# Expert output constants kept in SBUF for all tiles, and prepared weights stored in 24 pieces

## The diff under test

`post` holds the three constants of all eight experts for the whole phase, loaded once (three loads of 512 KB). VectorE reads the tile's expert number into a register and indexes `post` with it. The prepared weights are stored as 24 pieces, piece n when output n+3 is done (`yo_done` at n+4).

```diff
--- before.py
+++ after.py
@@ -27,6 +27,7 @@
 XB = 4
 XG = 8
 LEAD = 11
+KEPT_FROM = 4
 XN_ACT = 3
 W2_DVE = 4
 INV_PART = 8
@@ -114,7 +115,7 @@
         W2 = sb("W2", [P, E * FC, D])
         wrc = sb("wrc", [P, E])
         br = sb("br", [P, E])
-        post = sb("post", [P, XG, 3, D])
+        post = sb("post", [P, 3, E * D])
 
         stats = sb("stats", [P, NT, 6])
         mv = sb("mv", [P, NT, 2])
@@ -210,7 +211,7 @@
         br_loaded = sem("br_loaded")
         w1_loaded = sem("w1_loaded")
         w2_loaded = sem("w2_loaded")
-        post_loaded = [sem(f"post_loaded{n}") for n in range(XG)]
+        post_loaded = sem("post_loaded")
         const = sem("const")
         chain_v = sem("chain_v")
         chain_p = sem("chain_p")
@@ -321,6 +322,10 @@
                 sp.dma_start(W1h[:, :], scratch["w1h"]).then_inc(w1_loaded, 16)
                 sp.dma_start(W1l[:, :], scratch["w1l"]).then_inc(w1_loaded, 16)
 
+            if not prepares:
+                sp.dma_start(post[:, 0, :], scratch["c2"].partition_broadcast(P)).then_inc(post_loaded, 16)
+            sp.dma_start(post[:, 1, :], w["g2"].rearrange("e d -> (e d)").partition_broadcast(P)).then_inc(post_loaded, 16)
+            sp.dma_start(post[:, 2, :], w["be2"].rearrange("e d -> (e d)").partition_broadcast(P)).then_inc(post_loaded, 16)
             dst = x_rows.rearrange("(t p) d -> p t d", p=P)
             for half in range(2):
                 sp.wait_ge(xh_done, half + 1)
@@ -337,26 +342,26 @@
                 sp.dma_start(meanb[:, :], scratch["mean"].partition_broadcast(P)).then_inc(mean_loaded, 16)
                 sp.wait_ge(c2_stored, 16)
 
-            def keep_weights():
+            if prepares:
+                sp.dma_start(post[:, 0, :], scratch["c2"].partition_broadcast(P)).then_inc(post_loaded, 16)
+
+            def keep_piece(n):
+                kind, e = divmod(n, E)
+                if kind < 2:
+                    part = slice(e * F, (e + 1) * F)
+                    sp.wait_ge((w1h_done, w1l_done)[kind], E)
+                    sp.dma_start(scratch[("w1h", "w1l")[kind]][:, part], (W1h, W1l)[kind][:, part]).then_inc(kept_stored, 16)
+                else:
+                    part = slice(e * FC * D, (e + 1) * FC * D)
+                    sp.wait_ge(w2c_done, 1)
+                    sp.dma_start(scratch["w2c"][:, part], W2[:, e * FC:(e + 1) * FC, :].rearrange("p j d -> p (j d)")).then_inc(kept_stored, 16)
+
+            if prepares:
                 sp.dma_start(scratch["wrc"], wrc[:, :]).then_inc(kept_stored, 16)
                 sp.dma_start(scratch["w1un"], w1un[:, :]).then_inc(kept_stored, 16)
-                sp.wait_ge(w1h_done, E)
-                sp.dma_start(scratch["w1h"], W1h[:, :]).then_inc(kept_stored, 16)
-                sp.wait_ge(w1l_done, E)
-                sp.dma_start(scratch["w1l"], W1l[:, :]).then_inc(kept_stored, 16)
-                sp.wait_ge(w2c_done, 1)
-                sp.dma_start(scratch["w2c"], W2[:, :, :].rearrange("p j d -> p (j d)")).then_inc(kept_stored, 16)
-
-            rows_of = [scratch["c2"], w["g2"].rearrange("e d -> (e d)"), w["be2"].rearrange("e d -> (e d)")]
-            sp.wait_ge(routed, 1)
-            for i in range(NS):
-                if i >= XG:
-                    sp.wait_ge(yo_done, i - XG + 1)
-                e = sp.value_load(eid[0:1, i:i + 1], min_val=0, max_val=E - 1)
-                for part in range(3):
-                    sp.dma_start(post[:, i % XG, part, :], rows_of[part][bass.ts(e, D)].partition_broadcast(P)).then_inc(post_loaded[i % XG], 16)
-                if prepares and i == XG - 1:
-                    keep_weights()
+                for n in range(3 * E):
+                    sp.wait_ge(yo_done, n + KEPT_FROM)
+                    keep_piece(n)
 
             for buf in range(XB):
                 sp.wait_ge(y_stored[buf], 16 * len(range(buf, NS, XB)))
@@ -365,7 +370,7 @@
                     src = y_rows[k * TOK:(k + 1) * TOK, :].rearrange("(t p) d -> p t d", p=P)
                     sp.dma_start(Yk[:, k, halves[half], :], src[:, halves[half], :]).then_inc(yk_loaded[half][k], 16)
             if prepares:
-                sp.wait_ge(kept_stored, 80)
+                sp.wait_ge(kept_stored, 16 * (2 + 3 * E))
             if x_out is not None:
                 dst = x_out.rearrange("b (t p) d -> p (b t) d", p=P)
                 for half in range(2):
@@ -869,7 +874,7 @@
                 if live(i - 6):
 
                     dve.scalar_tensor_tensor(out=yg[:, par, :], in0=y[:, v, :], scalar=mvp[:, v, 1, 0:1],
-                                             in1=post[:, (i - 6) % XG, 1, :], op0=ALU.subtract, op1=ALU.mult).then_inc(scaled, 1)
+                                             in1=post[:, 1, bass.ts(experts[0], D)], op0=ALU.subtract, op1=ALU.mult).then_inc(scaled, 1)
                 if live(i - 4):
                     dve.wait_ge(y_done, i - 3)
                     dve.bn_stats(stat2[:, par, :], y[:, u, :]).then_inc(measured, 1)
@@ -879,16 +884,18 @@
                     dve.wait_ge(rs_done, i - 1)
                     dve.wait_ge(scaled, i - 5)
                     dve.scalar_tensor_tensor(out=yo[:, v, :], in0=yg[:, par, :], scalar=rsp[:, v, 1:2],
-                                             in1=post[:, (i - 6) % XG, 2, :], op0=ALU.mult, op1=ALU.add).then_inc(yo_done, 1)
+                                             in1=post[:, 2, bass.ts(experts.pop(0), D)], op0=ALU.mult, op1=ALU.add).then_inc(yo_done, 1)
                 if live(i):
                     dve.wait_ge(h_done, i + 1)
                     dve.bn_stats(stat1[:, par, :], h[:, par, :]).then_inc(measured, 1)
                 if live(i - 2):
                     dve.wait_ge(y_ps, i - 1)
                     dve.wait_ge(rs_done, i - 1)
-                    dve.wait_ge(post_loaded[(i - 2) % XG], 48 * ((i - 2) // XG) + 48)
+                    experts.append(dve.value_load(eid[0:1, i - 2:i - 1], min_val=0, max_val=E - 1))
+                    if i - 2 == 0:
+                        dve.wait_ge(post_loaded, 48)
                     dve.scalar_tensor_tensor(out=z[:, par, :], in0=ps_y[par][:, 0:D], scalar=rsp[:, v, 0:1],
-                                             in1=post[:, (i - 2) % XG, 0, :], op0=ALU.mult, op1=ALU.add).then_inc(z_done, 1)
+                                             in1=post[:, 0, bass.ts(experts[-1], D)], op0=ALU.mult, op1=ALU.add).then_inc(z_done, 1)
                 if not static or live(i) or live(i - 4):
                     dve.wait_ge(measured, 2 * i - 2 if not static else min(i + 1, NS) + min(max(i - 3, 0), NS))
                     dve.nop(nofuse=True)
@@ -900,6 +907,7 @@
                 if aggregated:
                     aggregated[-1].then_inc(mv_done, 1)
 
+            experts = []
             for i in range(NS + 6):
                 step(i, i % XB)
```

## The program it belongs to

```python
x = x + 0.5 * ffn(layernorm(x))       # mixture of experts, 8 experts, top 2 of them
x = x + attention(layernorm(x))       # 16 heads of 64, causal, 2 x 1024 tokens
x = x + 0.5 * ffn(layernorm(x))       # the same expert weights again

def ffn(xt):                          # xt: 2048 x 128
    p = softmax(xt @ Wr + br); probs, idx = top_k(p, 2); probs /= probs.sum(-1)
    h = layernorm(relu(einsum('td,edf->etf', xt, W1) + b1)) * g1 + be1    # F = 512
    y = layernorm(relu(einsum('etf,efd->etd', h, W2) + b2)) * g2 + be2    # D = 128
    return einsum('te,etd->td', gate, y)   # gate: probs at the two chosen experts
```

## The kernel as it stood

| what | value |
|---|---|
| time, median of 3 (lowest, highest) | 925.88 us (925.3, 927.58) |
| the profiled execution: its own time, its span | 922.32 us, 920.6 us |
| mean granted TensorE clock | 0.898 of full speed |
| busy share of the span: PE, DVE, ACT, POOL | 77%, 68%, 71%, 62% |
| DMA in all | 120979 packets, 88.39 MB |
| loads of the constants (78 of each of three rows, 64 KB each) | 7.3, 8.7 and 11.4 us from issue to landing |
| stores of W1h, W1l (1 MB each) and W2 (2 MB), first expert layer | 17.6, 20.6 and 26.1 us to landing |
| gathers of the second layer, 39 | 9.7 us to landing |
| VectorE idle before z until constants landed, whole kernel | 45.4 us, 24 times |
| DMA share from 80 to 100 us; TensorE busy there | 0.89; 8.89 of 20 us |
| TensorE busy from 60 to 80 us | 18.99 of 20 us |

### Profiler output for the unedited kernel

The page is one execution under the profiler, slowest core; times in us unless marked ns, Lnnn a source line. Parts: engine busy times, 40 slices in busy tenths (PEclk is TensorE's granted clock), DMA queues, the critical chain, the costliest instruction groups (busy, mean ns, idle before and its releaser), DMA issues. The chain is left out here.

```text
span 920.6 us, 25272 instructions
## 1 busy us (share of the span) xinstructions
PE 713.0 (77%) x7181; PEld 498.1 (54%) x7181; DVE 628.7 (68%) x1947; ACT 650.6 (71%) x1251; POOL 569.8 (62%) x625
## 2 busy tenths in 40 slices
PE   6966588820298999999999999999998526977950
PEld 5444365520264666666666666666665524655740
DVE  6864455635688778788877888888784393654753
ACT  5474366621477999999999999999999414754751
POOL 2254355622321988888998888889889304655632
PEclk9988889975689999999999999999999656988995
DMA  8149768545230344343334434333431247465525
GB/s 267 40 86 209 85 107 104 97 58 137 79 80 9 74 105 86 87 97 79 86 80 103 91 82 101 80 80 80 102 80 36 78 175 69 100 110 95 104 75 148
DMA packets 120979, 88.39 MB, mean 96 GB/s; under 512 B 46803, under 2 KB 102547, under 8 KB 120150
## 3 DMA queue, kind: packets, MB, share of 16 engines
q1 hardware_dynamic: 115926, 77.41, 41.5%
q0 software_dynamic: 4992, 10.23, 3.6%
HBM read 36.84 MB, written 12.46 MB: 54 GB/s over the span
## 5 line engine op out<-in xcount | busy, mean ns | idle before, releaser
L1234 POOL TENSOR_TENSOR at_Pl<-at_Pf,at_Ph 128x512 f16<-128x512 f32 x288 | 332.0, 1160 | 49.2 <-ACT at_Ph L1315 45.9
L1308 ACT ACTIVATE at_Pf<-at_bank,lnscale,at_unscale 128x512 f32<-128x512 f32 x288 | 223.2, 775 | 16.0 <-POOL at_Pl L1234 4.1
L1315 ACT ACTIVATE at_Ph<-at_Pf 128x512 f16<-128x512 f32 x288 | 179.4, 623 | 0.0
L1659 DVE CUSTOM_DVE_ANT_0 at_mx_masked<-at_bank,maskrow 128x128 bf16<-128x128 f32 (+3 forms) x256 | 125.0, 489 | 44.5 <-PE at_bank L1449 40.4
L403 POOL DMA_INDIRECT y_rows<-f_yo,f_sca_u x78 | 76.6, 982 | 120.5 <-DVE f_yo L881 116.3
L1486 PE MATMUL at_bank<-at_V,at_Ph 128*128 (+1 forms) x1152 | 140.5, 193 | 3.2 <-POOL at_Pl L1234 3.2
L398 POOL DMA_INDIRECT f_xg<-x_rows,f_gat_u x78 | 82.6, 1060 | 94.0 <-DVE f_gat_u L823 70.8
L1488 PE MATMUL at_bank<-at_V,at_Ph 128*128 (+1 forms) x1152 | 137.5, 193 | 0.0
L1490 PE MATMUL at_bank<-at_V,at_Pl 128*128 (+1 forms) x1152 | 136.8, 195 | 0.0
L1463 PE MATMUL at_bank<-at_QQ,at_KK 128*128 128x512 f16 (+3 forms) x384 | 126.2, 329 | 8.4 <-ACT at_Pf L1308 7.5
L1486 PEld LDWEIGHTS at_bank<-at_V,at_Ph 128*128 128x128 f16 x1152 | 109.0, 98 | 25.7 <-issue 6.7
(11 more groups left out here) (271 smaller groups left out, 1589.6 us busy)
## 6 DMA issues: line engine op xcount, KB each, us to landing
at_KK<-at_KH SPq DMA_DIRECT2D x64, 128.0 KB, 2.4
f_post<-c_kept SPq DMA_DIRECT2D x78, 64.0 KB, 7.3
f_post<-in_L_ffn_g_dram SPq DMA_DIRECT2D x78, 64.0 KB, 8.7
f_post<-in_L_ffn_be_dram SPq DMA_DIRECT2D x78, 64.0 KB, 11.4
f_Yk<-y_rows SPq DMA_DIRECT2D x8, 512.0 KB, 6.1
at_QQ<-at_QH SPq DMA_DIRECT2D x32, 128.0 KB, 2.3
at_QQ<-at_QL SPq DMA_DIRECT2D x32, 128.0 KB, 2.4
at_QM<-at_QH SPq DMA_DIRECT2D x32, 128.0 KB, 2.3
```

Source lines behind the costliest of these rows:

```text
L1234: pool.tensor_tensor(Pl[:, (NC * s + t) % RP, :], Pf[:, t % RF, :], Ph[:, (NC * s + t) % RP, :], ALU.subtract).then_inc(pl_done, 1)
L1308: act.activation(Pf[:, t % RF, :], ps_st[(s + t) % RS][:, :], ACT.Exp, bias=c["lnscale"][:, 0:1], scale=unscale[:, 0:1]).then_inc(exp_done, 1)
L1315: act.activation(Ph[:, (NC * s + t) % RP, :], Pf[:, t % RF, :], ACT.Copy).then_inc(ph_done, 1)
L1659: dve.tensor_tensor_reduce(out=mx_masked[:, t % 2, 0:cols], in0=ps_mx[t % 2][:, 0:cols], in1=c["maskrow"][:, 512 - cols:512], scale=1.0, s ...
```

## Measured

The kernel now needs 6.5% less time.

| | before | after |
|---|---|---|
| time, median (lowest to highest), 4 runs each | 925.59 us (922.82 to 927.58) | 865.78 us (862.51 to 868.40) |
| the profiled execution: span | 920.6 us | 860.8 us |
| first z to last z, first expert loop | 136.3 us | 96.6 us |
| first z to last z, second expert loop | 118.2 us | 96.7 us |
| gathers, issue to landing, median, first and second loop | 8.8, 9.7 us | 3.2, 2.6 us |

The ratio of after to before is 0.9354, 95% interval 0.9312 to 0.9397: 59.8 us less. The predicted range began at 866 us, so the measured median lies just outside it, on the fast side.

What follows compares the result with a forecast made beforehand. TensorE's pace was taken to bound the loops, which transfers delayed. From 925.9 us, minus 43 for the loops and 3 for first gathers, plus 1 for whole-row loads and 2 for register loads, gave 883 us, range 866 to 902 us.

Steps and rivals of the forecast that it cites:

- TensorE's pace bounds a clean loop at 2.58 us a tile, 98 us for 38 steps.: Both expert loops: where nothing is late, one tile's down products start 2.58 us after the previous tile's; 38 steps need 98 us.
- The loops lose 38 and 20 us, mostly on transfers.: First and second expert loops, 136.3 and 118.2 us against 98 us: mostly waits for constants and gathered rows.
- 10 us of the first loop's loss and 5 us of the second's stay: Expert loops: 10 of 38 us and 5 of 20 us left unrecovered, so 28 + 15 = 43 us gained.
- The lump of stores no longer blocks the queue, in the slice from 80 to 100 us.: First expert loop: 4 MB of weights pass spread over some 70 us instead of one lump; gathers stay partly late.
- The second loop's first gathers come 3 us sooner.: Start of the second expert loop: first gathers no longer meet 24 loads, about 3 us more gained.
- Three whole-row loads at the head of the second layer cost 1 us.: Ahead of the store of x: three whole-row loads, charged 1 us because the queue idles before the gathers there.
- The register load on VectorE costs 2 us in all.: Both loops: one register load a tile, 0.30 us on TensorE's queue, plus arithmetic; mostly hidden, 2 us charged.
- The rival, 928 us: Both loops: unhidden register load costs 47 us, gathers stay late, only 45 us of constant waits return; any slower result 0.04.

## Afterwards

### Why the prediction was off by the size of one term

Main cause, measured: the kernel before read one expert's three rows of 512 bytes from DRAM 128 times each, for every tile, and tiles of one expert follow each other. These loads made the gathers land after 8.8 and 9.7 us instead of 3.2 and 2.6 us, and the last gather of a loop is issued only about 8 us before TensorE needs its rows (818.8 and 826.8 us in the changed kernel's second loop). With the same loads added to the changed kernel, read by nobody, the kernel took 905.9 us, 0.9953 of the kernel before in that session; the changed kernel, in another session, takes 865.8 us. That the repeated rows make these loads dear, and not their number, shows in two runs with unread loads of g2 alone: 872.5 us when successive tiles read different rows, 996.4 us when about five tiles in a row read the same one. The second of these also took its address from a register; with the three old loads that made no difference (905.9 us with a register, 903.6 us without). The change takes them out, and 59.8 us with them.

- **TensorE's pace bounds a clean loop at 2.58 us a tile, 98 us for 38 steps.** Right: the loops now take 96.6 and 96.7 us, 2.54 us a tile.
- **The loops lose 38 and 20 us, mostly on transfers.** Right: 39.7 and 21.5 us came back.
- **10 us of the first loop's loss and 5 us of the second's stay, since the stores still pass and the gathers stay partly late.** This is the step that failed. Nothing stayed. Gathers land in 3.2 us (first loop, beside the 4 MB of stores) and 2.6 us (second loop), well inside their lead of about 8 us. The reason given, stores that still pass, holds for the first loop only, and the 5 us of the second loop, where no weights are stored, had none. The first loop with its stores takes 96.6 us, the second without them 96.7 us, so 4 MB of stores cost nothing beside resident constants. They do not even need their pieces: with resident constants and three whole stores, issued before the first z, the kernel took 864.6 us and the first loop 96.7 us. The allowance laid part of the late gathers on the stores; the 7.7 MB of small loads a loop were what made them late. The three whole stores landed in 8.3 to 11.1 us; amid the tiles and small loads of the kernel before they had taken 17.6 to 26.1 us. That the small loads slowed them is likely from this, not shown alone, since the place of the stores differed too. The Trainium skill, "DMA: Bandwidth & Descriptors", section "Issuing engines are not separate DMA queues", says that transfers from all issuing engines run on the same 16 DMA engines and interleave. The traces agree: loads from the sync engine's queue made GpSimd's gathers land after 8.8 and 9.7 us instead of 3.2 and 2.6.
- **The lump of stores no longer blocks the queue, in the slice from 80 to 100 us.** Half true, and worth next to nothing by itself. With the per-tile loads kept and only the stores cut into pieces, TensorE was busy for 13.84 us from 80 to 100 us, against 8.89 us in the kernel before and 19.62 us in the changed kernel; the time was 917.3 us against 918.0 us (ratio 0.9983, 0.9964 to 1.0002).
- **The second loop's first gathers come 3 us sooner.** About right: first gather to first z is 2.1 us shorter. This is from one trace of each kernel.
- **Three whole-row loads at the head of the second layer cost 1 us.** There nothing shows: the step from x to the found rows takes 31.1 us before and after. The first layer, where two of them now stand ahead of the store of x, had no charge, and there the first z comes 3.1 us later. VectorE waits 2.3 instead of 1.5 us for the row of means, TensorE starts 1.4 us later, and it runs longer at the lower of its two clock levels (1.2 and 2.4 GHz): the first full-speed products (1.15 us for eight, against 2.02 us) come at 63.0 us instead of 57.7 us. The profile shows 0.60 as granted clock from 45 to 60 us, after TensorE stood idle for 7.5 us, against 0.77 after 6.7 us. One trace does not size this: in the other kernels with this head the first z came anywhere from 62.6 to 67.8 us.
- **The register load on VectorE costs 2 us in all.** Right that it hides, too high by the 2 us: it takes 0.30 us on the queue, with 0.19 us of register arithmetic, and the pace is 2.54 us with it. VectorE is busy 15.84 of 20 us there, 2.0 us a tile, a little more than the 1.8 us assumed. The Trainium skill, "DMA: Bandwidth & Descriptors", section "Latency and other measured facts", gives a floor of about 0.6 us for a `tensor_load`; the trace shows 0.304 us in the median for this TENSOR_LOAD (0.299 to 0.550 us), and the measurement decides.
- **The rival, 928 us (the register load is not hidden, gathers stay late, only the 45 us of waits for constants return).** It did not come: the register load hid and the gathers came in time. Its picture, in which waiting and traffic are separate debts, was wrong in an instructive way. VectorE waited 45.4 us for constants in the kernel before; in the run with the old loads unread, where that wait was gone and the traffic stayed, the whole time was only 0.5% less.

The sum came to 43 us where 59.8 were measured. 15 of the missing 17 us are the allowance for gathers that would stay late. The loops' pace, 2.54 instead of 2.58 us a tile, gives 3 us more and the hidden register load 2 us; the first layer's head and end and the second layer's head take some 3 us of that back.

### What to carry to other kernels

A broadcast load of a short DRAM row to 128 partitions is 128 reads of the same bytes, and repeating it for every tile can make the other transfers late, as it did the gathers here; such rows belong in SBUF for the whole phase, with a register to index them. Before an allowance is made for transfers that "still pass", look at what is being transferred: 4 MB of stores with each byte once cost nothing beside resident constants, while 15.3 MB of repeated 512-byte reads over two loops cost about 60 us, with the waits for them. When a load is both waited for and in the way, take the two apart by issuing it unread: the wait that the profile shows need not be what it costs. And a busy share of the DMA engines is no measure of the harm: compare the packets a us that get through.

### What the runs showed of the hardware that was not expected

- Reads of one DRAM row of 512 bytes, repeated over several tiles, ran at 98 packets a us over a loop: at some 85 a us with the 16 engines 90 to 92% busy, but also at 79 a us with them 14.1% busy, and at 155 a us at 46.9% in another stretch. In a kernel whose successive tiles take turns among eight rows, 146 a us (14012 in 96 us) went through at 28.5%.
- Three unread loads of 64 KB a tile cost 8 us over the whole kernel when successive tiles read different rows, and 132 us when they read the same row (996.4 against 864.6 us; different sessions, with before at 908.7 and 918.0 us).
- The kernel before, with such loads, ranged from 908.7 to 925.6 us in its medians over four sessions. The kernel with resident constants took 865.8 and 864.6 us in the two sessions where it or its variant with whole stores ran.
